# First FFN of a fused two-layer transformer kernel: one of the eight comparison masks of each weight unit moved from VectorE to GpSimd

### Which function is being tuned?

```python
def nf4_quant_dequant(w):
    flat = w.reshape(-1, 64)
    absmax = jnp.max(jnp.abs(flat), axis=1, keepdims=True)
    normalized = flat / jnp.where(absmax == 0, 1.0, absmax)
    bounds = (NF4_CODE[:-1] + NF4_CODE[1:]) * 0.5
    idx = jnp.searchsorted(bounds, normalized)
    return (NF4_CODE[idx] * absmax).reshape(w.shape)
...
dq1, dq2, dq3 = map(nf4_quant_dequant, (w1, w2, w3))   # 1376x512, 1376x512, 512x1376
h = jax.nn.silu(x @ dq1.T) * (x @ dq2.T)
x = x + h @ dq3.T
```

### Which lines change?

GpSimd makes the first of the eight masks of each unit from 1 to 10 (`MASKS[0]`) right after it has normalised the unit, with the same operation, into a buffer of its own (`marked_first`); before units above 1 it waits until TensorE has used the first VectorE mask of the unit before, which comes behind the private one in the order of the sums. VectorE makes the other seven in a ring of the remaining four buffers, and its eighth place in the order is empty. Semaphore `s_vn` counts three per unit (two of the normalisation and one of the mask), and the waits on it are renumbered. The load of the second FFN's first weights waits for the last of these GpSimd masks too.

```diff
--- before.py
+++ after.py
@@ -1075,10 +1075,14 @@
             def blocks(self, a):
                 return a.rearrange("p (b c) -> p b c", c=BS)
 
+            def normalised(self, i):
+
+                return 3 * i + 1 if i else 2
+
             def masks(self, i):
 
 
-                return len(STEPS) + len(MASKS) * i, len(SIGNS) * i
+                return len(STEPS) + (len(MASKS) - 1) * i, len(SIGNS) * i
 
             def prepare(self, dve, i):
 
@@ -1091,7 +1095,8 @@
                 yield
                 link.ready()
                 link(dve.tensor_copy(am32[:, :, :].rearrange("p c (b two) -> p (c b) two", two=2), am[:, :].unsqueeze(2).to_broadcast([P, 2 * D // BS, 2])), False)
-                wait(dve, self.s_vn, 2 * (i - 1))
+                if i >= 2:
+                    dve.wait_ge(self.s_vn, self.normalised(i - 2))
 
                 link(dve.scalar_tensor_tensor(out=ra12[:, :], in0=am[:, :], scalar=0.0, in1=am[:, :],
                                               op0=ALU.is_equal, op1=ALU.add), False)
@@ -1175,28 +1180,37 @@
             def compare(self, dve, unit, i, n, over):
 
 
-                k = (MASKS if i else STEPS)[n]
+                k = (MASKS[1:] if i else STEPS)[n]
                 made = unit.masks(i - 1)[0] + n if i else n
                 place = made - len(STEPS) if i else made
                 if n == 0:
-                    dve.wait_ge(unit.s_vn, 2 * (i + 1))
+                    dve.wait_ge(unit.s_vn, unit.normalised(i))
                 if place >= len(over):
                     dve.wait_ge(unit.s_used, made - len(over) + 1)
                 first = NF4_STEPS[k][0] if k not in SIGNS or k >= ZERO else -NF4_STEPS[k][0]
                 dve.tensor_scalar(over[place % len(over)], unit.vn[i % 2][:, :], NF4_BOUNDS[k], first,
                                   ALU.is_le if k < ZERO else ALU.is_gt, ALU.mult).then_inc(unit.s_over, 1)
 
+            def compare_first(self, pool, unit, i, first):
+
+                k = MASKS[0]
+                pool.wait_ge(unit.s_vn, unit.normalised(i))
+                if i > 1:
+                    pool.wait_ge(unit.s_used, unit.masks(i - 2)[0] + 1)
+                pool.tensor_scalar(first, unit.vn[i % 2][:, :], NF4_BOUNDS[k], NF4_STEPS[k][0],
+                                   ALU.is_le if k < ZERO else ALU.is_gt, ALU.mult).then_inc(unit.s_vn, 1)
+
             def sign(self, act, unit, i, n, signs):
 
                 made = unit.masks(i - 1)[1] + n
                 if n == 0:
-                    act.wait_ge(unit.s_vn, 2 * (i + 1))
+                    act.wait_ge(unit.s_vn, unit.normalised(i))
                 if made >= len(signs):
                     act.wait_ge(unit.s_used_sign, made - len(signs) + 1)
                 act.activation(signs[made % len(signs)], unit.vn[i % 2][:, :], ACT.Sign, scale=SIGN_LINES[n][0],
                                bias=self.offset[:, n:n + 1]).then_inc(unit.s_sign, 1)
 
-            def accumulate(self, pe, unit, i, at, over, signs):
+            def accumulate(self, pe, unit, i, at, over, signs, marked_first=None):
 
 
                 k, last = STEPS[at], len(STEPS) - 1
@@ -1205,8 +1219,11 @@
                     mask = signs[made % len(signs)]
                     pe.wait_ge(unit.s_sign, made + 1)
                     used = unit.s_used_sign
+                elif i and k == MASKS[0]:
+                    mask, used = marked_first, None
+                    pe.wait_ge(unit.s_vn, unit.normalised(i) + 1)
                 else:
-                    made = unit.masks(i - 1)[0] + MASKS.index(k) if i else at
+                    made = unit.masks(i - 1)[0] + MASKS.index(k) - 1 if i else at
                     mask = over[(made - len(STEPS) if i else made) % len(over)]
                     pe.wait_ge(unit.s_over, made + 1)
                     used = unit.s_used
@@ -1220,7 +1237,8 @@
                             rows = slice(TILE * r, TILE * (r + 1))
                             prod = pe.matmul(bank[r][TILE * c:TILE * (c + 1), 0:SEG], self.diag[rows, first + part, :],
                                              mask[rows, c * SEG:(c + 1) * SEG], **ends)
-                prod.then_inc(used, 1)
+                if used:
+                    prod.then_inc(used, 1)
 
         def ffn0(w3_in, w12_in, code, xT1, xq, w1_parts, tables, next_ffn):
 
@@ -1242,7 +1260,7 @@
                 norm2 = LayerNorm(ctx, "f0_n2", x2, xn, xT1, QT)
                 weights1 = SplitWeights([v[:, h * WQKV1:(h + 1) * WQKV1] for v in vn for h in range(2)], "w1", wqkv1, w1_parts)
                 marks = [mark_home[:, i * MARK:(i + 1) * MARK] for i in range(NBUF + NSIGN)]
-                over, signs = marks[:NBUF], marks[NBUF:]
+                over, signs, marked_first = marks[1:NBUF], marks[NBUF:], marks[0]
                 dq = sb(ctx, "nf_dq", [P, TILES, SEG])
                 w12p = [[sb(ctx, f"f0_w12_{a}{i}", [P, 2, DT, P], F16) for a in ("gate", "up")] for i in range(2)]
                 w3_hi, w3_lo = [sb(ctx, f"f0_w3_{k}", [P, HT0, D], F16) for k in ("hi", "lo")]
@@ -1278,12 +1296,12 @@
                             w12_in.place(sp, i)
                             if i + 2 < HT0:
 
-                                sp.wait_ge(s_vn, 2 * (i + 1))
+                                sp.wait_ge(s_vn, w12_in.normalised(i))
                                 w12_in.load(sp, i + 2)
                         for dst, of in tables:
                             sp.dma_start(dst, of).then_inc(s_rope, 16)
                         next_ffn.scales(sp)
-                        sp.wait_ge(s_vn, 2 * HT0)
+                        sp.wait_ge(s_vn, w12_in.normalised(LAST) + 1)
                         for n in (0, 1, 2):
                             next_ffn.load(sp, n)
                         masks, made = w12_in.masks(LAST)
@@ -1303,11 +1321,13 @@
                             pool.wait_ge(s_hhi, i + 1)
                             pool.tensor_tensor(hT_lo[:, i, :], hb[i % 2], hT_hi[:, i, :], ALU.subtract).then_inc(s_hlo, 1)
 
+                        code.compare_first(pool, w12_in, 1, marked_first)
                         for m in range(QT):
                             norm1.power(pool, m)
                         clear_shared(pool)
                         for i in range(2, HT0):
                             w12_in.normalise(pool, i, w3_in)
+                            code.compare_first(pool, w12_in, i, marked_first)
                             if i >= 3:
                                 h_low(i - 3)
                         for n in (0, 1, 2):
@@ -1373,8 +1393,8 @@
                                                     w12_in.prepare(dve, i + 2) if i + 2 < HT0 else ())
 
                             def mask(n):
-                                if new:
-                                    code.compare(dve, w12_in, i, n, over)
+                                if new and n:
+                                    code.compare(dve, w12_in, i, n - 1, over)
 
                             def some(n):
                                 for _ in itertools.islice(small, n):
@@ -1512,7 +1532,7 @@
                                     if at == 0:
 
                                         pe.wait_ge(s_dq, TILES * i)
-                                    code.accumulate(pe, w12_in, i, at, over, signs)
+                                    code.accumulate(pe, w12_in, i, at, over, signs, marked_first)
 
                         for i in range(1, HT0 + 1):
                             if i >= 2:
@@ -2043,7 +2063,7 @@
                 if g == NG - 1 and u == 1:
                     for i in (2, 3):
 
-                        sp.wait_ge(self.w12_in.s_vn, 2 * (i - 1))
+                        sp.wait_ge(self.w12_in.s_vn, self.w12_in.normalised(i - 2))
                         self.w12_in.load(sp, i)
 
             def prepare(self, dve, i):
```

### What did one profiled run look like?

One profiled execution on the slowest core, in us unless ns is written; L12 is line 12 of the kernel. 1 busy time (PEld: TensorE's weight loads), 2 busy tenths in 40 slices (PEclk: granted clock), 3 DMA queues, 4 the chain that ended last, 5 costly groups with the idle time before them and its releaser, 6 DMA issues. The chain is left out here.

```text
span 525.8 us, 14790 instructions; the slowest of 8 cores (515.7 to 525.8 us)
## 1 busy us (share of the span) xinstructions
PE 425.1 (81%) x6364; PEld 214.2 (41%) x6364; DVE 409.3 (78%) x742; ACT 281.6 (54%) x363; POOL 171.0 (33%) x198
## 2 busy tenths in 40 slices
PE   3498888878368899999997999776479778499996
PEld 2163333323243444444443443344145454245453
DVE  5769887897988999999997876858486775367555
ACT  2325555646259988888887845135165566112011
POOL 4511333585132332232337257248012330000000
PEclk9999597979758999999998999868577998779999
DMA  8931300020011111222043090204130420000000
GB/s 231 285 69 63 102 5 5 16 55 30 4 42 43 24 28 47 46 44 46 5 116 119 2 284 37 82 2 158 57 102 17 163 82 2 1 0 1 0 22 20
DMA packets 31681, 32.29 MB, mean 61 GB/s; under 512 B 12160, under 2 KB 23680, under 8 KB 31616
## 3 DMA queue, kind: packets, MB, share of 16 engines
q1 hardware_dynamic: 30608, 30.66, 20.2%
q10 hardware_dynamic: 1008, 0.69, 0.6%
HBM read 26.90 MB, written 0.79 MB: 53 GB/s over the span
## 5 line engine op out<-in xcount | busy, mean ns | idle before, releaser
L1196 ACT ACTIVATE mark_home<-nf_vn,nf_offset 128x1536 f16<-128x1536 f32 x70 | 106.6, 1566 | 2.5 <-PEq L513 2.5
L1186 DVE TENSOR_SCALAR mark_home<-nf_vn 128x1536 f16<-128x1536 f32 x95 | 104.9, 1121 | 0.8 <-PE score L1221 0.8
L672 DVE TENSOR_REDUCE a_Mx<-score 128x2 f32<-128x256 f32 (+2 forms) x96 | 79.4, 861 | 20.9 <-PE score L821 20.5
L646 ACT ACTIVATE a_PT<-score 128x1024 f32<-128x1024 f32 (+2 forms) x80 | 64.4, 811 | 56.1 <-PE score L849 34.8
L1221 PE MATMUL score<-mark_home,nf_diag 32*32 32x384 f16 x3520 | 66.0, 348 | 13.2 <-DVE mark_home L1186 7.5
L1221 PEld LDWEIGHTS score<-mark_home,nf_diag 32*32 32x32 f16 x3520 | 34.6, 89 | 50.9 <-issue 16.0
L558 POOL TENSOR_SCALAR_AFFINE_SELECT a_PT<-a_PT 128x256 f32<-128x256 f32 x64 | 29.6, 482 | 39.7 <-ACT a_PT L646 39.3
L865 PE MATMUL turn<-a_PT,a_V 128*32 128x128 f32 (+5 forms) x512 | 39.9, 422 | 1.5 <-DVE a_msp L682 1.4
L1304 POOL TENSOR_TENSOR f_hT_lo<-f_xn,f_hT_hi 128x512 f16<-128x512 f32 x11 | 17.7, 1607 | 69.7 <-ACT f_hT_hi L1589 69.7
L1142 POOL TENSOR_TENSOR nf_vn<-row_home,nf_ra 128x1024 f32<-128x1024 f32 x11 | 25.1, 2280 | 24.7 <-ACT mark_home L1196 12.2
L821 PE MATMUL score<-mask_q,ident_b 64*128 64x128 bf16 (+1 forms) x192 | 30.1, 243 | 0.0
(11 more groups left out here) (246 smaller groups left out, 986.4 us busy)
## 6 DMA issues: line engine op xcount, KB each, us to landing
row_home<-in_w SPq DMA_DIRECT2D x44, 128.0 KB, 3.0
mark_home<-in_w SPq DMA_DIRECT2D x3, 1024.0 KB, 7.4
w_home<-in_w SPq DMA_DIRECT2D x4, 704.0 KB, 12.1
w_raw<-in_wqkv SPq DMA_DIRECT2D x4, 512.0 KB, 9.1
xres<-in_w SPq DMA_DIRECT2D x2, 1024.0 KB, 6.2
ao<-in_w SPq DMA_DIRECT2D x2, 1024.0 KB, 6.9
nf_vn<-in_wqkv SPq DMA_DIRECT2D x4, 384.0 KB, 9.7
mark_home<-a_qs SPq DMA_DIRECT2D x21, 64.0 KB, 2.6
```

The lines of the kernel that those rows point to most:

```text
L646: act.activation(PT[hh][:, :, chunk_at[c]:chunk_at[c] + chunk_n[c]], score[pair_of["T", s, hh, c]][:, :, 0:chunk_n[c]], ACT.Exp, scale=sca ...
L672: dve.tensor_reduce(Mx[:, u, :, e, qt], score[pair_of["S", g, hh, t]][:, :, s_at[qt]:s_at[qt] + KEYS * (qt + 1)], AX.X, ALU.max).then_inc( ...
L1186: dve.tensor_scalar(over[place % len(over)], unit.vn[i % 2][:, :], NF4_BOUNDS[k], first, ALU.is_le if k < ZERO else ALU.is_gt, ALU.mult).t ...
L1196: act.activation(signs[made % len(signs)], unit.vn[i % 2][:, :], ACT.Sign, scale=SIGN_LINES[n][0], bias=self.offset[:, n:n + 1]).then_inc( ...
```

### How fast was the old version?

| | us |
|---|---|
| median of three runs | 539.23 (525.91 to 545.59) |
| profiled execution, its own time | 527.5 |
| its span (slowest core, core 6) | 525.8 |
| busy: TensorE, VectorE, ScalarE, GpSimd | 425.1, 409.3, 281.6, 171.0 |

### What happened to the run time?

Run time went up by 10.9%.

The kernel got slower by a tenth: 583.56 us (median of four runs, 580.57 to 586.86) against 542.41 us for the kernel before (four runs, 525.91 to 547.26); the ratio is 1.109 with a 95% interval of 1.101 to 1.117. The profiled execution took 580.57 us, span 578.8, against a span of 525.8 before: 53 us more.

The account below looks back on a forecast made before the run. VectorE had little slack, but TensorE's wait for ScalarE's last sign mask helped close the loop. Ten units at 0.6 us lost each, 6 us, plus 1 us for the later weight load made 7 us: 546 us, range 533 to 560.

Parts of the forecast that it names:

- what the saved mask is worth: Steady units of the first FFN: of the 0.95 us taken off VectorE, hardly any reaches the end.
- where the collision is: VectorE's mask at 230.33 falls into GpSimd's, started near 230; VectorE's later masks come 1.1 to 2.0 us late.
- GpSimd's duration: GpSimd's new mask of 1,536 elements in each unit: estimated at 2.4 us, perhaps as little as 1.5 us.
- the strongest case: GpSimd's mask takes 3 us and holds VectorE off throughout: 1.4 us or more per unit, kernel 555 us.
- what is absorbed and what follows: At each unit's end, about 0.9 us of VectorE's lateness is absorbed; 0.6 us per unit remains, 6 us over ten.
- 0.9 us of slack: At the unit's end, about 0.9 us of lateness absorbed, as TensorE wasn't waiting for the unit's last mask.
- The 1 us set aside: Load of the second FFN's weights: comes later, adding 1 us to the kernel.

### Why was the prediction wrong?

The prediction was 546 us, 7 us of loss. The kernel took 583.56 us, 1.109 of its time before (1.101 to 1.117), and the span grew by 53 us. Its picture of the place was right, its sizes weren't.

**The main cause.** GpSimd makes the mask in one instruction of 5.38 us, and a VectorE mask that begins 0.25 us behind it takes 5.94 us instead of 0.95: it is held for 4.99 us. VectorE's later masks come 5 us late in each unit, TensorE and ScalarE run dry, and a unit takes 20 to 22 us instead of 14.80. With the GpSimd mask cut to 32 columns and all else unchanged, the unit was 14.79 us and the kernel at 0.991 (0.986 to 0.996) of the time before. With the full GpSimd mask but the three VectorE masks that fall beside it or just behind it in a slower form (1.74 us each) that isn't held, the ratio was 1.026 (1.020 to 1.032) instead of 1.109. With the same GpSimd work in four pieces of 384 columns, the kernel took 527.86 us in one run, and the kernel before 524.91 to 529.72 on the same chip.

**Right: what the saved mask is worth.** The prediction said that hardly any of the 0.95 us taken off VectorE would reach the end, since the scaling behind it waits for TensorE anyway and the loop is closed by ScalarE's last mask. With the 32-column mask VectorE had 1.1 us less work per unit and the unit stayed at 14.79 us. The 0.9% that the whole kernel gained there lies outside the steady units and is only in part accounted for.

**Right: where the collision is.** It said that the private buffer comes free when TensorE has used the unit's second mask, and that one of VectorE's masks, now the fourth of its seven, would fall into the GpSimd instruction. It does, 0.25 us behind its start. It also took VectorE to be held for nearly the rest of the GpSimd instruction, and in this kernel it was: for 4.99 us of the 5.13 that were left.

**The step that failed first: GpSimd's duration.** It was put at 1.5 to 2.4 us from two other one-input instructions, a cast (291 ns for 128 elements) and a select (482 ns for 256), and 3 us was the strongest case. It measured 5.38 us, so that VectorE's later masks came 5 us late and not 1.1 to 2.0; against 0.32 us for 32 columns that is 3.4 ns an element. The multiplication is part of it, as the compare alone took 4.08 us, which is still 2.5 ns an element by the same reckoning. Two other operations, on 128 and 256 elements, were no measure for it. GpSimd's two-input product of 1,024 elements, 1.90 us at its shortest, was in the trace and would have warned that elements here can cost 1.9 ns, though for 1,536 even that gives only 2.9 us.

**The step that failed next: what is absorbed and what follows.** The prediction took the lateness of VectorE less 0.9 us of slack, and put 0.6 us on each unit; over eight units it was 6.2 us each. In the unit read in detail nothing of the 4.99 us was absorbed: 5.15 us were added from VectorE's product just ahead of the held mask to the next scaling. And there was a term that the sum didn't have, TensorE's clock. While TensorE waited (3.09 us at one point), its granted clock, 1.00 in these units before, fell to a mean between the levels of 1.2 and 2.4 GHz (0.5 and 1.0): 0.57 in the stretch behind the wait and 0.81 in the hidden products, although these ran without a gap. The stretch of the hidden products, from one scaling to VectorE's next product, took 7.39 us instead of 6.06. That is 1.33 us per unit, a fifth of the loss. The low clock may also be why nothing was absorbed: in the stretch at 0.57 TensorE was busy for 6.60 of 7.30 us, and VectorE, through with what comes ahead of the scaling, stood idle for 1.24 us, waiting for TensorE. No run changed the clock alone, so this share isn't shown.

**The ring of four** had no part: the kernel before with four buffers took 0.999 (0.996 to 1.002) of its time. The 1 us set aside for the later load of the next weights wasn't measured apart; 49.9 of the 53 us lie in eight steady units.

**The nature of the hold.** The Trainium skill, "SBUF — State Buffer", section "Who interferes with whom", says that VectorE's two-port modes and GpSimd share a port pair, that who issues first gets it for the whole instruction, and that the other blocks fully. The single instruction of 1,536 columns agrees: the VectorE mask was held for 4.99 us and ended 0.81 us after GpSimd's. The cut ones don't: begun 0.28 us into a GpSimd instruction of 768 columns, the mask was held for 0.41 us, and for 0.08 us with 384. The measurement decides: on this chip the hold isn't simply the rest of the instruction in front. Nor does its length alone decide, as beside a GpSimd product of two inputs and only 1.04 us two masks took 2.69 us instead of two times 0.95. Why the hold jumps between 768 and 1,536 columns stays open. The same section excepts the VectorE form that also writes out its accumulator, and the run with that form agrees: the masks took 1.74 us beside the full GpSimd mask and 1.74 us behind its end.

### What carries over to other kernels?

Before work is moved to GpSimd, take its duration from a row of the same operation and length; if there is none, let the range of the estimate be wide, and ask what VectorE does in that time. A long GpSimd instruction that begins just ahead of a fast VectorE one can cost VectorE its whole length, and the same work in a few shorter instructions may cost nothing. And work taken off an engine is worth only what the wait behind it leaves: here nothing in a steady unit, in a loop that another engine closes. Where TensorE is made to wait, add what the lower clock takes from the stretch behind: here a wait of 3.09 us was followed by 1.33 us lost in products that ran without a gap.

### What did the runs show of the hardware?

- GpSimd's two-step instruction (compare, then multiply) on f32 to f16: 0.32 us for 32 columns, 5.38 for 1,536. With the compare alone: 4.08 us.
- A VectorE mask begun 0.25 to 0.28 us into it was held for 4.99 us at 1,536 columns (3.66 with the compare alone), 0.41 at 768, 0.08 at 384. With the pieces it is GpSimd that is slowed: 2.05 us for a piece of 384 columns where the median is 1.67, and 3.93 us instead of 2.78 for one of 768 begun 0.03 us behind a VectorE mask.
- VectorE's form with a row sum took 1.74 us where the plain one takes 0.95, and ran unhindered beside GpSimd.
- TensorE's granted clock was 1.00 in a unit of the kernel before, and 0.71 in a unit of the kernel after, in which it was made to wait.
